# Reordering prob transposes, tile finishing and the last pass of a fused cross-attention and FFN kernel on one core

## The chip, the core and the metric

The kernel runs on 1 core of one Trainium2 chip. The metric is the device time of the whole program in microseconds; lower is better. Names of engines: PE is TensorE (PEld its weight loads), DVE VectorE, ACT ScalarE, POOL GpSimd, SP SyncE.

## What is computed

Two residual blocks on x (2 x 1024 x 256): cross-attention with a context of 77 rows and 8 heads, then an FFN whose weights come as integers with scales. All in float32.

```python
x = x + attn(layernorm(x), ctx)      # sim = q k^T / 8; softmax; @ v; @ Wo + bo
u = layernorm(x)
mu, var = mean(u), var(u)
h = (u - mu) * rsqrt(var + 1e-5) * gamma + beta
w1 = (fc1_q - 128) * fc1_scales      # 256 x 1024, by groups of 128 rows
w2 = (fc2_q - 128) * fc2_scales      # 1024 x 256
y = silu(h @ w1 + b1)
x = x + u + 0.5 * (y @ w2 + b2)
```

## The kernel before

The 2048 rows are 16 tiles of 128 rows, taken in pairs: 8 pairs, a = 0 to 7 (LAST is 7); j is the tile in a pair. Products in full precision are made of three matmuls each: every operand is split into a high part (_hi) and the rest (_lo), and PE adds hi x hi, hi x lo and lo x hi. So what PE reads has mostly gone through ACT (the _hi copy) and DVE or POOL (the _lo difference).

A prologue folds Wq and Wk into m, and Wv and Wo into vw, for both batches. Then work is pipelined over pairs. In the text "pass a" is the part of the loop with the index a: attention of pair a, FFN of pair a-1, and the end of the FFN of pair a-2. The steps of a pair, by the names of their helpers:

- scores(a, j) on PE, 12 matmuls each, into the double banks S0 and S1. DVE takes the maxima and subtracts them (score_maxima and subtract_maxima, together shift_scores), ACT takes the exponential, DVE sums and inverts (invert_sums), POOL multiplies (normalize).
- prob_transposes(a, j), five PE transposes into S1 (j = 0) and S0 (j = 1); ACT writes pT_hi (prob_hi), DVE pT_lo (prob_lo); attention_out(a, j), 15 matmuls each, into T0 and T1; DVE adds it to x_sb and takes the statistics (add_attention, mv2).
- rsqrt2(a) on POOL makes the second norm's factors out of mv2 of both tiles, in nine short instructions; DVE applies them (make_hn), PE transposes hn (h_transposes, four), ACT scales (scale_h, hT), DVE splits (split_h, hT_hi and hT_lo for each half c).
- fc1(a, p), p = 0 to 3, 12 matmuls each, into H1, H0, H1, H0. hidden(a, p) on ACT applies silu and writes y_hi; lower_y(a, p) writes y_lo, on POOL for all pairs but the last and on DVE there.
- fc2(a, j, blocks), three matmuls for each of 8 blocks m of the hidden width, into T0 or T1. For j = 0 each even m waits for lower_y(a, m // 2). finish_tile(a, j) on DVE adds half of it to x_sb, after add_b2(a) on POOL, which in turn needs residual(a) on ACT. SP stores the tile.

Every engine runs its own program in the order written, and waits on semaphores: filled counts a bank's fills, freed its releases. The order on each engine is written out by hand: on PE the list at L863 to L900, on DVE L647 to L671, on POOL L311 to L320, on ACT L457 to L476. The first fc1 of a pair waits until split_h has freed the bank of the transposes:

```python
if p == 0:
    wait_freed(pe, f"HT{f}")
```

Of the kernel before, what the change touches and what calls it, by code (L numbers as in the profile page):

```python
# [21 lines left out]
def build_program(nc, x, ctx_in, wq, wk, wv, wo, bo, gamma, beta, q1, s1, b1, q2, s2, b2, out):  # L22
# [6 lines left out]
    LAST = NA - 1  # L29
# [45 lines left out]
    with ExitStack() as stack:  # L75
# [118 lines left out]
        with nc.Block() as block:  # L194
# [38 lines left out]
            def _(pool):  # L233
# [23 lines left out]
                def rsqrt2(a):  # L257

                    o = a % 2
                    for j in range(UT):  # L260
                        pool.wait_ge(mv2_done, a * UT + j + 1)
                        nc.gpsimd.tensor_scalar(vars2[:, o, 1, j:j + 1], mv2[:, o, j, 1:2], 1.0 + EPS, EPS * EPS,
                                                ALU.mult, ALU.add).then_inc(vars2_done, 1)
                        pool.wait_ge(vars2_done, a * 3 + j + 1)
                        nc.gpsimd.tensor_tensor(rstd2[:, o, 1, j:j + 1], vars2[:, o, 1, j:j + 1], neg_half[:, 0:1],
                                                ALU.pow).then_inc(rstd2_done, 1)
                    nc.gpsimd.tensor_scalar(vars2[:, o, 0, :], mv2[:, o, :, 1], EPS, None, ALU.add).then_inc(vars2_done, 1)
                    pool.wait_ge(vars2_done, a * 3 + 3)
                    nc.gpsimd.tensor_tensor(rstd2[:, o, 0, :], vars2[:, o, 0, :], neg_half[:, 0:UT], ALU.pow).then_inc(res_rstd_done, 1)

                    pool.wait_ge(res_rstd_done, a + 1)
                    nc.gpsimd.tensor_scalar(res_scale[:, o, :], rstd2[:, o, 0, :], 1.0, None, ALU.add).then_inc(shift_done, 1)
                    nc.gpsimd.tensor_scalar(neg_rstd2[:, o, :], rstd2[:, o, 0, :], -1.0, None, ALU.mult).then_inc(neg_rstd_done, 1)
                    pool.wait_ge(neg_rstd_done, a + 1)
                    nc.gpsimd.tensor_tensor(res_shift[:, o, :], mv2[:, o, :, 0], neg_rstd2[:, o, :], ALU.mult).then_inc(shift_done, 1)
# [7 lines left out]
                def lower_y(f, p):  # L283
                    pool.wait_ge(y_hi_done, f * HP + p + 1)
                    two = slice(2 * p, 2 * p + 2)
                    nc.gpsimd.tensor_tensor(y_lo[:, two, :], y[:, two, :], f32(y_hi[:, two, :]), ALU.subtract).then_inc(y_lo_done, 1)  # L286
# [24 lines left out]
                for a in range(1, NA):  # L311
                    normalize(a, 0)
                    normalize(a, 1)
                    if a < LAST:
                        rsqrt1(a + 1)
                    for p in range(HP):
                        lower_y(a - 1, p)
                    rsqrt2(a)
                    add_b2(a - 1)
                add_b2(LAST)  # L320

# [1 line left out]
            def _(act):  # L323
# [44 lines left out]
                def prob_hi(a, j):  # L368
                    r = wait_filled(act, f"PT{a}.{j}")
                    nc.scalar.activation(flat(pT_hi[:, j, :, :]), r[:, 0:JC * P], ACT.Copy).then_inc(p_hi_done, 1)  # L370
# [15 lines left out]
                def hidden(f, p):  # L386
                    name = f"F1.{f}.{p}"
                    r = wait_filled(act, name)
                    if f:
                        act.wait_ge(y_lo_done, (f - 1) * HP + p + 1)  # L390
                    for q in range(2):
                        m = 2 * p + q
                        ins = nc.scalar.activation(y[:, m, :], r[:, q * W:(q + 1) * W], ACT.Silu, bias=b1_sb[:, m:m + 1])  # L393
                    ins.then_inc(freed[place[name][0]], 1)
                    wait_freed(act, name)
                    two = slice(2 * p, 2 * p + 2)
                    nc.scalar.activation(y_hi[:, two, :], y[:, two, :], ACT.Copy).then_inc(y_hi_done, 1)  # L397
# [59 lines left out]
                for a in range(2, NA):  # L457
                    exponential(a, 0)
                    scale_h(a - 1)
                    exponential(a, 1)  # L460
                    nc.scalar.activation(table_probe[:, :], neg_half[:, 0:1], ACT.Silu)
                    hidden(a - 1, 0)
                    hidden(a - 1, 1)
                    prob_hi(a, 0)
                    hidden(a - 1, 2)
                    prob_hi(a, 1)
                    hidden(a - 1, 3)
                    if a < LAST:
                        nc.scalar.activation(table_probe[:, :], neg_half[:, 0:1], ACT.Exp)
                        x_hi(a + 1)  # L470
                    residual(a - 1)
# [7 lines left out]
            def _(dve):  # L479
# [37 lines left out]
                def score_maxima(a, j):  # L517
                    name = f"S{a}.{j}"
                    s = wait_filled(dve, name)[:, :].rearrange("p (n c) -> p n c", n=2)[:, :, 0:HALF].rearrange("p n (h j) -> p n h j", j=J)
                    nc.vector.tensor_reduce(smax[:, j, :].rearrange("p (n h) -> p n h", n=2), s, AX_X, ALU.max).then_inc(max_done, 1)  # L520

                def subtract_maxima(a, j):
                    bank = place[f"S{a}.{j}"][0]
                    s = ps[bank][:, :].rearrange("p (n c) -> p n c", n=2)[:, :, 0:HALF].rearrange("p n (h j) -> p n h j", j=J)
                    mx = smax[:, j, :].rearrange("p (n h) -> p n h", n=2)
                    dve.wait_ge(max_done, a * UT + j + 1)
                    nc.vector.tensor_tensor(probs[:, j, 0:HJ].rearrange("p (n h j) -> p n h j", n=2, j=J), s,  # L527
                                            mx.unsqueeze(3).to_broadcast([P, 2, HEADS // 2, J]), ALU.subtract).then_inc(freed[bank], 1)
# [43 lines left out]
                def finish_tile(f, j):  # L572
                    name, n = f"F2.{f}.{j}", f * UT + j
                    r = wait_filled(dve, name)
                    dve.wait_ge(res_done, f + 1)
                    nc.vector.scalar_tensor_tensor(x_sb[:, n, :], r[:, 0:D], 0.5, x_sb[:, n, :], ALU.mult,
                                                   ALU.add).then_inc(freed[place[name][0]], 1)
# [68 lines left out]
                make_hn(1)  # L646
                for a in range(2, NA):  # L647
                    shift_scores(a, 0)
                    score_maxima(a, 1)
                    subtract_maxima(a, 1)  # L650
                    split_h(a - 1)
                    invert_sums(a, 0)
                    invert_sums(a, 1)
                    finish_tile(a - 2, 0)
                    finish_tile(a - 2, 1)
                    if a < LAST:
                        stats1(a + 1)
                    prob_lo(a, 0)
                    prob_lo(a, 1)
                    add_attention(a, 0)  # L660
                    add_attention(a, 1)
                    if a < LAST:
                        x_lo(a + 1)
                    make_hn(a)
                split_h(LAST)
                finish_tile(LAST - 1, 0)
                finish_tile(LAST - 1, 1)
                for p in range(HP):
                    lower_y(LAST, p)
# [4 lines left out]
            def _(pe):  # L674
# [189 lines left out]
                for a in range(2, LAST):  # L864
                    scores(a, 0)
                    scores(a, 1)
                    fc2(a - 2, 1, range(1))
                    h_transposes(a - 1)
                    fc2(a - 2, 1, range(1, M))
                    fc1(a - 1, 0)  # L870
                    fc1(a - 1, 1)
                    prob_transposes(a, 0)
                    fc1(a - 1, 2)
                    prob_transposes(a, 1)
                    fc1(a - 1, 3)
                    attention_out(a, 0)
                    attention_out(a, 1)
                    x_transposes(a + 1)
                    fc2(a - 1, 0, range(M if a < LAST - 1 else 5))
                scores(LAST, 0)  # L880
                scores(LAST, 1)
                fc2(LAST - 2, 0, range(5, M))
                h_transposes(LAST - 1)
                fc2(LAST - 2, 1)
                fc1(LAST - 1, 0)
                fc1(LAST - 1, 1)
                prob_transposes(LAST, 0)
                fc1(LAST - 1, 2)
                prob_transposes(LAST, 1)
                fc1(LAST - 1, 3)  # L890
                attention_out(LAST, 0)
                attention_out(LAST, 1)
                fc2(LAST - 1, 0)
                h_transposes(LAST)
                fc2(LAST - 1, 1)
                for p in range(HP):
                    fc1(LAST, p)
                for ms in (range(4), range(4, 6), range(6, M)):
# [27 lines left out]
```

## Time and profile before

| | us |
|---|---|
| median of 3 runs (193.2 to 193.64) | 193.51 |
| the profiled execution | 193.64 |
| its span, from the first to the last instruction | 191.9 |
| PE busy | 184.8 (96%) |
| DVE busy | 124.4 (65%) |
| ACT busy | 121.7 (63%) |
| POOL busy | 116.0 (60%) |
| share of PE in the chain that ended last | 85% |

The program's time is the span and 1.7 us around it. A timeline row has the start in us from the span's beginning, the duration, the engine, the line, the operation with output and inputs, how many instructions are merged, and in brackets the idle time before it and what ended that. Matmuls overlap, so a row's duration is longer than the distance to the next. The chain of waits goes back from the last instruction, at each step to what released it or to the instruction before it on its engine; the share of PE in it is in the table.

### The profile page before, as it was taken

Reading aid. Unit: us, or ns where it says so; the run is one execution under the profiler, and the core shown is the slowest. Engines: PE = TensorE matmul, PEld = TensorE weight load, DVE = VectorE, ACT = ScalarE, POOL = GpSimd, SP = SyncE. Lnnn points to the kernel's source line nnn. Section 1 sums busy time; section 2 is a strip of 40 time slices with the busy share of each in tenths; the row PEclk is TensorE's granted clock in tenths of the full one; section 3 lists DMA queues with packets and bytes.
Section 4 is the critical chain, followed back from the end, with each engine's and each line's share of the span. In section 5 each row is a group of like instructions: output and inputs, shape, how many; then the busy total and the mean of one; then the engine's idle time right before and its main releaser. Section 6 shows DMA issues by size and latency. Waiting matters only on the chain.

```text
span 191.9 us, 3879 instructions
## 1 busy us (share of the span) xinstructions
PE 184.8 (96%) x1502; PEld 181.4 (95%) x1502; DVE 124.4 (65%) x262; ACT 121.7 (63%) x227; POOL 116.0 (60%) x159
## 2 busy tenths in 40 slices
PE   6999989989899999999999999999999999999994
PEld 6989879789899999999999999999999999999894
DVE  0097997999969464964496558846693668165441
ACT  3157790499918981898378935895289717952580
POOL 5031997459983977098708962597449663768020
PEclk9999999999999999999999999999999999999999
DMA  6995793000000100010001000100001000100101
GB/s 168 318 406 148 219 388 110 2 0 4 2 0 0 58 0 0 3 55 0 3 0 55 3 0 0 33 29 0 0 19 40 0 3 0 55 3 0 55 3 55
DMA packets 9480, 10.72 MB, mean 56 GB/s; under 512 B 2268, under 2 KB 8183, under 8 KB 9335
## 3 DMA queue, kind: packets, MB, share of 16 engines
q1 hardware_dynamic: 8837, 9.70, 15.2%
q10 hardware_dynamic: 626, 0.79, 1.5%
q8 instruction: 12, 0.20, 0.4%
q14 instruction: 5, 0.04, 0.1%
HBM read 8.38 MB, written 2.10 MB: 55 GB/s over the span
## 4 chain that ended last, share of the span: by engine, by line
PE 85%; DVE 12%; issue 1%; ACT 0%; POOL 0%; POOLq 0%
PE T L801 22%; PE H L789 20%; PE S L756 13%; PE T L777 13%; PE S L763 4%; PE S L710 3%; PE S L688 2%; DVE w_lo L587 2%; PE T L740 2%; DVE hT_lo L569 1%; DVE q_sb L581 1%; PE H L740 1%; PE T L729 1%; PE T L695 1%; DVE smax L520 1%
## 5 line engine op out<-in xcount | busy, mean ns | idle before, releaser
L286 POOL TENSOR_TENSOR y_lo<-y,y_hi 128x512 fp32r<-128x512 f32 x28 | 37.5, 1363 | 3.0 <-ACT y_hi L397 2.9
L254 POOL TENSOR_TENSOR probs<-probs,rsum 128x616 f32<-128x616 f32 x16 | 19.1, 1218 | 32.3 <-DVE rsum L539 32.3
L789 PE MATMUL H<-hT_hi,w_hi 128*128 128x256 f32 x128 | 37.2, 291 | 1.2 <-issue 0.8
L801 PE MATMUL T<-w_hi,y_hi 128*128 128x256 f32 x128 | 36.8, 288 | 0.5 <-DVE w_lo L587 0.5
L801 PE MATMUL T<-w_lo,y_hi 128*128 128x256 f32 x128 | 35.7, 279 | 0.0
L801 PE MATMUL T<-w_hi,y_lo 128*128 128x256 f32 x128 | 35.7, 279 | 0.0
L789 PE MATMUL H<-hT_hi,w_lo 128*128 128x256 f32 x128 | 35.7, 279 | 0.0
L789 PE MATMUL H<-hT_lo,w_hi 128*128 128x256 f32 x128 | 35.6, 278 | 0.0
L393 ACT ACTIVATE y<-H,vec 128x256 f32<-128x256 f32 x64 | 26.6, 468 | 8.3 <-PE H L789 8.3
L366 ACT ACTIVATE probs<-probs,rstd 128x616 f32<-128x616 f32 x16 | 12.9, 807 | 27.4 <-DVE probs L527 27.4
L789 PEld LDWEIGHTS H<-hT_hi,w_hi 128*128 128x128 f32 x128 | 24.1, 188 | 1.8 <-issue 1.2
L544 DVE TENSOR_TENSOR pT_lo<-S,pT_hi 128x640 fp32r<-128x640 f32 x16 | 13.1, 824 | 18.9 <-ACT pT_hi L370 18.9
L801 PEld LDWEIGHTS T<-w_hi,y_hi 128*128 128x128 f32 x128 | 24.1, 188 | 0.7 <-DVE w_lo L587 0.7
L789 PEld LDWEIGHTS H<-hT_lo,w_hi 128*128 128x128 f32 x128 | 24.1, 189 | 0.0
L789 PEld LDWEIGHTS H<-hT_hi,w_lo 128*128 128x128 f32 x128 | 24.1, 188 | 0.0
L801 PEld LDWEIGHTS T<-w_lo,y_hi 128*128 128x128 f32 x128 | 24.1, 188 | 0.0
L801 PEld LDWEIGHTS T<-w_hi,y_lo 128*128 128x128 f32 x128 | 24.0, 188 | 0.0
L777 PE MATMUL T<-vw_hi,pT_hi 128*128 128x256 f32 x80 | 22.8, 285 | 0.0
L777 PE MATMUL T<-vw_hi,pT_lo 128*128 128x256 f32 x80 | 22.6, 283 | 0.0
L777 PE MATMUL T<-vw_lo,pT_hi 128*128 128x256 f32 x80 | 22.6, 282 | 0.0
L397 ACT ACTIVATE y_hi<-y 128x512 fp32r<-128x512 f32 x32 | 20.2, 633 | 1.0
L520 DVE TENSOR_REDUCE smax<-S 128x8 f32<-128x616 f32 x16 | 12.8, 799 | 12.4 <-PE S L756 11.9
(119 smaller groups left out, 461.3 us busy)
## 6 DMA issues: line engine op xcount, KB each, us to landing
q_sb<-in_L_ffn_fc_q SPq DMA_DIRECT2D x2, 1024.0 KB, 8.1
out_x<-x_sb SPq DMA_DIRECT2D x16, 128.0 KB, 1.8
x_sb<-in_x SPq DMA_DIRECT2D x7, 256.0 KB, 8.2
s_sb<-in_L_ffn_fc_scales SPq DMA_DIRECT2D x2, 512.0 KB, 11.4
s_sb<-in_L_ffn_fc_scales SPq DMA_DIRECT2D x1, 1024.0 KB, 7.8
wq_sb<-in_L_xattn_Wq SPq DMA_DIRECT2D x1, 512.0 KB, 5.7
wo_sb<-in_L_xattn_Wo SPq DMA_DIRECT2D x1, 512.0 KB, 8.2
wk_sb<-in_L_xattn_Wk ACTq DMA_DIRECT2D x1, 384.0 KB, 4.3
```

What stands on the lines that cost most here:

```text
L254: nc.gpsimd.tensor_tensor(p, p, rsum[:, j, :].unsqueeze(2).to_broadcast([P, HEADS, J]), ALU.mult).then_inc(norm_done, 1)
L286: nc.gpsimd.tensor_tensor(y_lo[:, two, :], y[:, two, :], f32(y_hi[:, two, :]), ALU.subtract).then_inc(y_lo_done, 1)
L366: nc.scalar.activation(probs[:, j, 0:HJ], probs[:, j, 0:HJ], ACT.Exp, scale=rstd1[:, t:t + 1]).then_inc(exp_done, 1)
L393: ins = nc.scalar.activation(y[:, m, :], r[:, q * W:(q + 1) * W], ACT.Silu, bias=b1_sb[:, m:m + 1])
L397: nc.scalar.activation(y_hi[:, two, :], y[:, two, :], ACT.Copy).then_inc(y_hi_done, 1)
L520: nc.vector.tensor_reduce(smax[:, j, :].rearrange("p (n h) -> p n h", n=2), s, AX_X, ALU.max).then_inc(max_done, 1)
L544: nc.vector.tensor_tensor(flat(pT_lo[:, j, :, :]), ps[bank][:, 0:JC * P], flat(f32(pT_hi[:, j, :, :])), ALU.subtract).then_inc(freed[bank], 1)
L756: ins = mm(o, xt[:, c, j * P:(j + 1) * P], m[:, b, c, h, :], start=n == 0, stop=n == len(steps) - 1)
L763: ins = nc.tensor.transpose(r[:, m * P:(m + 1) * P], probs[:, j, m * P:(m + 1) * P], ident[:, :])
L777: ins = mm(r[:, 0:D], p[:, j, m, :], v[:, b * JC + m, :], start=n == 0, stop=n == len(steps) - 1)
L789: ins = mm(r[:, q * W:(q + 1) * W], wt[:, c, m * P:(m + 1) * P], ht[:, c, :], start=i == 0, stop=i == len(steps) - 1)
L801: ins = mm(o, yt[:, m, j * P:(j + 1) * P], wt[:, m, :], start=m == 0 and i == 0, stop=m == M - 1 and i == 2)
```

## The change

Four things, all of them changes of order; every engine executes the same instructions as before.

1. Passes 2 to 6, PE: the two prob_transposes stand together after the second fc1 group; before, the third fc1 group stood between them. On ACT both prob_hi stand ahead of the third hidden.
2. Passes 2 to 6, DVE: finish_tile(a-2, 0) stands ahead of split_h(a-1) instead of behind invert_sums. (shift_scores is the same two calls as before.)
3. The fc2 of pair 5 ahead of the last scores has four blocks instead of five; the others follow the scores.
4. Pass 7 and after it: both prob_transposes stand after the first fc1 group and attention after the second, ahead of the third and fourth. fc2 of pair 6 is taken in pieces: blocks 0 to 3 of tile 0, 0 to 2 of tile 1, 4 to 7 of tile 0, h_transposes(7), then the rest of tile 1. On ACT both prob_hi stand ahead of the first hidden. On POOL rsqrt2(7) stands ahead of the third lower_y of pair 6 instead of behind the fourth. On DVE finish_tile(6, 0) stands ahead of split_h(7).

```diff
@@ POOL
                     for p in range(HP):
+                        if a == LAST and p == 2:
+                            rsqrt2(a)
                         lower_y(a - 1, p)
-                    rsqrt2(a)
+                    if a < LAST:
+                        rsqrt2(a)
                     add_b2(a - 1)
@@ ACT
                     nc.scalar.activation(table_probe[:, :], neg_half[:, 0:1], ACT.Silu)
+                    if a == LAST:
+                        prob_hi(a, 0)
+                        prob_hi(a, 1)
                     hidden(a - 1, 0)
                     hidden(a - 1, 1)
-                    prob_hi(a, 0)
+                    if a < LAST:
+                        prob_hi(a, 0)
+                        prob_hi(a, 1)
                     hidden(a - 1, 2)
-                    prob_hi(a, 1)
                     hidden(a - 1, 3)
@@ DVE
                     shift_scores(a, 0)
-                    score_maxima(a, 1)
-                    subtract_maxima(a, 1)
+                    shift_scores(a, 1)
+                    if a < LAST:
+                        finish_tile(a - 2, 0)
                     split_h(a - 1)
                     invert_sums(a, 0)
                     invert_sums(a, 1)
-                    finish_tile(a - 2, 0)
+                    if a == LAST:
+                        finish_tile(a - 2, 0)
                     finish_tile(a - 2, 1)
...
                     make_hn(a)
+                finish_tile(LAST - 1, 0)
                 split_h(LAST)
-                finish_tile(LAST - 1, 0)
                 finish_tile(LAST - 1, 1)
@@ PE
                     fc1(a - 1, 0)
                     fc1(a - 1, 1)
                     prob_transposes(a, 0)
+                    prob_transposes(a, 1)
                     fc1(a - 1, 2)
-                    prob_transposes(a, 1)
                     fc1(a - 1, 3)
                     attention_out(a, 0)
                     attention_out(a, 1)
                     x_transposes(a + 1)
-                    fc2(a - 1, 0, range(M if a < LAST - 1 else 5))
+                    fc2(a - 1, 0, range(M if a < LAST - 1 else M // 2))
                 scores(LAST, 0)
                 scores(LAST, 1)
-                fc2(LAST - 2, 0, range(5, M))
+                fc2(LAST - 2, 0, range(M // 2, M))
                 h_transposes(LAST - 1)
                 fc2(LAST - 2, 1)
                 fc1(LAST - 1, 0)
+                prob_transposes(LAST, 0)
+                prob_transposes(LAST, 1)
                 fc1(LAST - 1, 1)
-                prob_transposes(LAST, 0)
-                fc1(LAST - 1, 2)
-                prob_transposes(LAST, 1)
-                fc1(LAST - 1, 3)
                 attention_out(LAST, 0)
                 attention_out(LAST, 1)
-                fc2(LAST - 1, 0)
+                fc1(LAST - 1, 2)
+                fc1(LAST - 1, 3)
+                fc2(LAST - 1, 0, range(4))
+                fc2(LAST - 1, 1, range(3))
+                fc2(LAST - 1, 0, range(4, M))
                 h_transposes(LAST)
-                fc2(LAST - 1, 1)
+                fc2(LAST - 1, 1, range(3, M))
```

DVE in pass 6, before: scores of pair 6 (smax, probs), the split of hT, the sums, then the FFN results of pair 4 from the banks T0 and T1 (x_sb<-T0, x_sb<-T1).

```order
L527 TENSOR_TENSOR probs<-S1,smax 128x616
L567 CAST hT_hi<-hT 128x256
L569 TENSOR_TENSOR hT_lo<-hT,hT_hi 128x256
L567 CAST hT_hi<-hT 128x256
L569 TENSOR_TENSOR hT_lo<-hT,hT_hi 128x256
L536 TENSOR_REDUCE ssum<-probs 128x8
L539 RECIPROCAL rsum<-ssum 128x8
L536 TENSOR_REDUCE ssum<-probs 128x8
L539 RECIPROCAL rsum<-ssum 128x8
L576 SCALAR_TENSOR_TENSOR x_sb<-T0,x_sb 128x256
L576 SCALAR_TENSOR_TENSOR x_sb<-T1,x_sb 128x256
```

The same place now (line numbers are those of the changed file):

```order
L534 TENSOR_TENSOR probs<-S1,smax 128x616
L583 SCALAR_TENSOR_TENSOR x_sb<-T0,x_sb 128x256
L574 CAST hT_hi<-hT 128x256
L576 TENSOR_TENSOR hT_lo<-hT,hT_hi 128x256
L574 CAST hT_hi<-hT 128x256
L576 TENSOR_TENSOR hT_lo<-hT,hT_hi 128x256
L543 TENSOR_REDUCE ssum<-probs 128x8
L546 RECIPROCAL rsum<-ssum 128x8
L543 TENSOR_REDUCE ssum<-probs 128x8
L546 RECIPROCAL rsum<-ssum 128x8
L583 SCALAR_TENSOR_TENSOR x_sb<-T1,x_sb 128x256
```

The x_sb<-T0 instruction moved up over the split and both sums; x_sb<-T1 kept its place.

POOL in pass 7, before: the four y_lo differences of pair 6, rsqrt2(7) (vars2 to res_shift), then add_b2 of pairs 6 and 7.

```order
L286 TENSOR_TENSOR y_lo<-y,y_hi 128x512 x4
L262 TENSOR_SCALAR vars2<-mv2 128x1
L265 TENSOR_TENSOR rstd2<-vars2,neg_half 128x1
L262 TENSOR_SCALAR vars2<-mv2 128x1
L265 TENSOR_TENSOR rstd2<-vars2,neg_half 128x1
L267 TENSOR_SCALAR vars2<-mv2 128x2
L269 TENSOR_TENSOR rstd2<-vars2,neg_half 128x2
L272 TENSOR_SCALAR res_scale<-rstd2 128x2
L273 TENSOR_SCALAR neg_rstd2<-rstd2 128x2
L275 TENSOR_TENSOR res_shift<-mv2,neg_rstd2 128x2
L280 TENSOR_TENSOR x_sb<-x_sb,b2_half 128x512 x2
```

The same place now:

```order
L286 TENSOR_TENSOR y_lo<-y,y_hi 128x512 x2
L262 TENSOR_SCALAR vars2<-mv2 128x1
L265 TENSOR_TENSOR rstd2<-vars2,neg_half 128x1
L262 TENSOR_SCALAR vars2<-mv2 128x1
L265 TENSOR_TENSOR rstd2<-vars2,neg_half 128x1
L267 TENSOR_SCALAR vars2<-mv2 128x2
L269 TENSOR_TENSOR rstd2<-vars2,neg_half 128x2
L272 TENSOR_SCALAR res_scale<-rstd2 128x2
L273 TENSOR_SCALAR neg_rstd2<-rstd2 128x2
L275 TENSOR_TENSOR res_shift<-mv2,neg_rstd2 128x2
L286 TENSOR_TENSOR y_lo<-y,y_hi 128x512 x2
L280 TENSOR_TENSOR x_sb<-x_sb,b2_half 128x512 x2
```

The nine instructions of rsqrt2(7) moved up over two of the four y_lo differences.

## Rows read from the trace of the kernel before

**Rows 1.** The page's slices: granted PE clock in each fortieth, tenths of full speed.

```profile
PEclk9999999999999999999999999999999999999999
```

**Rows 2.** Chain of waits: start us, us, engine, line; scores of passes 5, 6.

```profile
114.09 3.39 PE S L756 x24
...
134.26 3.39 PE S L756 x24
```

**Rows 3.** Timeline of DVE, pass 6: first and last operation of the split.

```profile
139.24 0.28 DVE L567 CAST hT_hi<-hT 128x256 fp32r<-128x256 f32 x1
...
140.23 0.43 DVE L569 TENSOR_TENSOR hT_lo<-hT,hT_hi 128x256 fp32r<-128x256 f32 x1
```

**Rows 4.** Timeline of PE's weight loads, pass 6: fc2, fc1, transposes of probabilities, fc1.

```profile
140.53 0.19 PEld L801 LDWEIGHTS T<-w_hi,y_lo 128*128 128x128 f32 x1
140.71 0.19 PEld L789 LDWEIGHTS H<-hT_hi,w_hi 128*128 128x128 f32 x1
...
143.54 0.57 PEld L763 LDWEIGHTS S<-ident,probs 128*128 128x128 f32 x5
144.08 0.19 PEld L789 LDWEIGHTS H<-hT_hi,w_hi 128*128 128x128 f32 x1
```

**Rows 5.** Timeline of DVE, pass 6: both finish_tile and what follows them.

```profile
142.41 0.72 DVE L576 SCALAR_TENSOR_TENSOR x_sb<-T,x_sb 128x256 f32<-128x256 f32 x2
143.05 0.42 DVE L483 BATCH_NORM_STATS2 bn<-x_sb 128x6 f32<-128x256 f32 x1
```

**Rows 6.** Timeline of POOL: the prologue and passes 2, 6 and 7.

```profile
23.36 1.23 POOL L254 TENSOR_TENSOR probs<-probs,rsum 128x616 f32<-128x616 f32 x1
...
60.99 2.39 POOL L254 TENSOR_TENSOR probs<-probs,rsum 128x616 f32<-128x616 f32 x2 [2.89 <-DVE rsum L539]
...
141.68 2.39 POOL L254 TENSOR_TENSOR probs<-probs,rsum 128x616 f32<-128x616 f32 x2 [5.21 <-DVE rsum L539]
...
145.28 3.80 POOL L286 TENSOR_TENSOR y_lo<-y,y_hi 128x512 fp32r<-128x512 f32 x3
...
161.41 1.22 POOL L254 TENSOR_TENSOR probs<-probs,rsum 128x616 f32<-128x616 f32 x1 [4.66 <-DVE rsum L539]
...
175.81 1.29 POOL L280 TENSOR_TENSOR x_sb<-x_sb,b_half 128x512 f32<-128x512 f32 x1
```

**Rows 7.** Timeline of PE's weight loads: first transposes of probabilities, prologue and pass 2.

```profile
24.65 0.53 PEld L763 LDWEIGHTS S<-ident,probs 128*128 128x128 f32 x5 [0.81 <-issue]
...
62.77 0.57 PEld L763 LDWEIGHTS S<-ident,probs 128*128 128x128 f32 x5
```

**Rows 8.** Timeline of DVE, end of pass 6: xT_lo for the last scores.

```profile
152.36 0.69 DVE L515 TENSOR_TENSOR xT_lo<-S,xT_hi 128x512 fp32r<-128x512 f32 x1
```

**Rows 9.** Timeline of PE's weight loads, pass 7: first scores, second fc1 group.

```profile
153.16 0.19 PEld L756 LDWEIGHTS S<-m_hi,xT_hi 128*128 128x128 f32 x1
...
162.29 0.19 PEld L789 LDWEIGHTS H<-hT_hi,w_hi 128*128 128x128 f32 x1
```

**Rows 10.** Timeline of PE's weight loads, last part: fc2, h_transposes(7), fc2, fc1(7).

```profile
171.16 0.19 PEld L801 LDWEIGHTS T<-w_hi,y_hi 128*128 128x128 f32 x1
...
173.88 0.19 PEld L801 LDWEIGHTS T<-w_hi,y_lo 128*128 128x128 f32 x1
174.21 0.42 PEld L710 LDWEIGHTS S<-ident,hn 128*128 128x128 f32 x4
...
177.30 0.19 PEld L801 LDWEIGHTS T<-w_hi,y_lo 128*128 128x128 f32 x1
178.11 0.19 PEld L789 LDWEIGHTS H<-hT_hi,w_hi 128*128 128x128 f32 x1 [0.62 <-DVE hT_lo L569]
```

**Rows 11.** Timeline of DVE, last part: the first half of the split of hT(7).

```profile
175.50 0.29 DVE L567 CAST hT_hi<-hT 128x256 fp32r<-128x256 f32 x1 [1.35 <-ACT hT L375]
175.83 1.56 DVE L569 TENSOR_TENSOR hT_lo<-hT,hT_hi 128x256 fp32r<-128x256 f32 x1
```

**Rows 12.** The page's costliest groups, columns as named there: pT_lo, busy us and mean ns.

```profile
L544 DVE TENSOR_TENSOR pT_lo<-S,pT_hi 128x640 fp32r<-128x640 f32 x16 | 13.1, 824 | 18.9 <-ACT pT_hi L370 18.9
```

## The prediction, made before the changed kernel was run

> **What bounds the kernel now.** I read the slices first: TensorE (PE) is busy nearly throughout and its granted clock is full in every slice [rows 1]. Then the chain of waits in order of time: in the passes it names only PE lines, and one pass lasts 20.17 us, from 114.09 to 134.26 [rows 2]. So PE's own sequence is the time, and any edit that makes PE wait is paid in full, since no engine behind it can give that back. The question for a pure reordering is therefore how much slack stands behind each wait of PE. I read that from the starts of the weight loads (PEld), since a load carries the wait: a load that starts as soon as the one before allows (0.12 us for these matmuls) had slack; one that starts 0.05 us after another engine's last piece of work had none.
>
> The decisive finding is in pass 6 (a = 6). VectorE (DVE) splits the transposed hidden rows: hT_hi at 139.24, the last hT_lo from 140.23 for 0.43 us, so to 140.66 [rows 3]. PE's last fc2 load is at 140.53, so fc1 could load at 140.65; it loads at 140.71 [rows 4], 0.05 us after hT_lo. The chain calls this PE work, yet PE is already released by DVE, with a wait of 0.06 us. I found the same 0.05 us in all five passes a = 2 to 6: DVE and PE finish together, and every added DVE operation ahead of that split delays PE by its whole length. DVE itself has no gap there: its four score operations and the split stand back to back.
>
> **The change, part by part.** No instruction is added or removed; nothing but positions move, so each term is a wait made or removed. No DMA is moved; only the condition of the even output stores comes earlier, which nobody waits for.
>
> *finish_tile ahead of split_h, passes 2 to 6.* Its inputs are long there (bank T0 was filled in the pass before, and POOL added b2 at its end), so it runs at once. Two of them take from 142.41 to 143.05 until the next operation starts [rows 5]: 0.32 us each; I take 0.33, since the hand-over to what follows is part of it. The split, PE's first fc1 load and the sums of the exponentials all come 0.33 us later. No cover exists [rows 3, 4]. 5 x 0.33 = **+1.65**. Bounds: 0 if DVE had slack that I do not see, 0.42 (its whole duration) a pass, so 2.1. I take the pitch, because the operations behind it follow at once. In pass 7 the order stays as it was.
>
> *Both probability transposes together, passes 2 to 6.* The second set now stands five transposes behind the first. In pass 6 the first load is at 143.54 and what follows five transposes loads at 144.08 [rows 4]. GpSimd (POOL) normalizes both tiles from 141.68 for 2.39 us, to 144.07 [rows 6]. The price of the hand-over from POOL to PE I take from the prologue: normalize of the first tile runs from 23.36 for 1.23, to 24.59 [rows 6], and the waiting transposes load at 24.65 [rows 7]: 0.06 to 0.07 us. The second set can start at 144.14: a wait of 0.06. In pass 2 it is 60.99 + 2.39 + 0.07 = 63.45 [rows 6] against 62.77 + 0.54 = 63.31 [rows 7]: 0.14. Both sides of this race start from the same split, so the 0.33 cancels in it. The three passes between lie in the same span; five times the mean of 0.10 is **+0.5**. Bounds 0 and 0.7. Joining them saves nothing on PE: the 0.54 us are five transposes at 0.11 each, with no cost of switching in them that a second set could share. ScalarE takes both pT_hi before the third hidden group; PE needs pT_lo only at attention, over 1 us later, so that hides.
>
> *Four instead of five hidden blocks of fc2 ahead of the last scores.* xT_lo runs from 152.36 for 0.69, to 153.05 [rows 8], so the scores can load at 153.10. Before they load at 153.16 [rows 9]. Without three fc2 matmuls (0.34 us) PE arrives at 152.82: **+0.28**. The 0.34 us of work itself comes back behind the scores. Bounds 0.2 and 0.35.
>
> *Pass 7, transposes after one fc1 group instead of two.* PE reaches that place at 162.29 [rows 9]. POOL normalizes from 161.41, the first tile in 1.22 us, both in 2.39 as in pass 6 [rows 6]: the first is ready at 162.63 + 0.07 = 162.70, the second at 163.80 + 0.07 = 163.87. Waits: 0.41 for the first set; the second could start 0.54 later at 163.24 and waits 0.63. **+1.04**. Its inputs do not come earlier with it: the split waits there for hT of the same h_transposes, which also pace PE. Bounds 0.8 and 1.2. ScalarE then takes pT_hi twice before the hidden groups, so attention is not late: between the first set and attention PE has a wait of 0.63, five transposes (0.54) and an fc1 group (1.4), 2.6 us, and pT_lo lasts 0.82 [rows 12] behind a pT_hi of about the same. Bank H1 is free long before fc1's third group, which now follows attention.
>
> *POOL: rsqrt2(7) between lower_y(6,1) and lower_y(6,2).* Before, PE leaves attention with the fc2 load at 171.16 [rows 10], and POOL is through rsqrt2 at 175.81, where add_b2 starts [rows 6]: 4.65 us later. rsqrt2 hangs on the statistics of that same attention, so this distance stays. The third y_lo now starts there, takes 1.27 (three in 3.80 [rows 6]), and PE may use it at 4.65 + 1.28 + 0.07 = 6.00. PE needs it after 24 fc1 matmuls (2.76) and 21 of fc2 (21 x 0.118 = 2.47), at 5.23: 0.77 of waiting. Six matmuls (0.71) later, at 6.71, it needs the fourth, ready at 7.26: 0.55. **+1.31**. Bounds: 0.3, if the statistics come earlier or POOL's short steps are shorter, and 1.7.
>
> *h_transposes(7) and the split of the last pass.* Before, the transposes load at 174.21 where the load before (173.88) allows 174.01 [rows 10]: they waited 0.2 for hn. Now hn is ready far ahead: **-0.20**. Before, fc1(7) loads at 178.11, the last fc2 load being at 177.30 [rows 10], so it waits 0.69. Its cause is visible: hT_lo takes 1.56 us at 175.83 instead of 0.43 [rows 11], and add_b2 on POOL runs from 175.81 for 1.29 [rows 6]; hT_lo ends 0.29 after it. In the new order add_b2 follows the fourth y_lo and is over by about 0.9 us before the split starts, so the split takes its normal 1.42 (139.24 to 140.66 [rows 3]). From hT_hi at 175.50 [rows 11] that would be 176.92, and fc1 at 176.98. But the fc2 behind the transposes has 15 matmuls instead of 24, and ends 9 x 0.118 = 1.06 earlier, at 177.42 - 1.06 = 176.36. Wait 0.62 instead of 0.69: **-0.07**. finish_tile(6,0), now ahead of this split, fits between add_b2 and hT. Of the clash the Trainium skill says, in SBUF — State Buffer, section "SBUF: two separate sides", that VectorE with two SBUF inputs and GpSimd share one pair of ports as an exclusive lock, held for the whole instruction by whoever starts first. By that rule the trace agrees (a start 0.02 us later, blocked for the whole add_b2), and the 1.56 us ends once add_b2 is out of the way; a reading without it is the third rival below.
>
> **The sum.** 1.65 + 0.5 + 0.28 + 1.04 + 1.31 - 0.20 - 0.07 = +4.51 us. The profiled execution took 193.64 us with a span of 191.9, so 198.15; it is 0.13 over the median of 193.51, so against the median I predict **198.0**.
>
> **Rivals.**
> Slack in the loop: if finish_tile does not push the split (DVE waits for something there that the profile hides), 1.65 falls away: 196.4. Against it: five passes with the same 0.05 us from hT_lo to the load. 10%.
> POOL early: rsqrt2 does not hold back y_lo, as POOL's short operations are rough in a profile; 1.3 falls away: 196.7. For it: several of them wait on each other, not on work. 10%.
> The slow hT_lo stays: if it is not add_b2 but the place in the program that makes the 1.56, the split costs 1.13 more behind a shorter fc2: 199.1. Against it: the same instruction takes 0.43 in each pass where POOL is idle. 8%.
> The faster side: the last pass is what counts and attention earlier pays. Its mechanism is POOL's add_b2 off the split and hn ready before its transposes: at most 0.69 + 0.20 = 0.89, so 192.6. It decides only if fewer than 0.89 us of new waits arise, that is, if the loop's edge of 0.05 us and the 1.04 of pass 7 both vanish. 3%.
> Nothing to measure: new waits and the 0.89 cancel: 193.5. 2%.
> Forecast as summed: 67%.
>
> **How the numbers follow.** A measurement of this kernel tells 0.2% (0.4 us) from no change. Faster 3%, same 2%, slower 95%. The range reaches down to the second rival and up to the third, and takes in the bounds of the large terms around the forecast: 196.6 to 199.3. The first rival, the faster and the unmeasurable case stay outside, 15% together.
>
> **What would show it.** In the profile after: VectorE's x_sb<-T operation before hT_hi in passes 2 to 6 and a pass of about 20.6 us instead of 20.17; PE weight loads waiting 0.4 us for hT_lo; in pass 7 two waits for normalize of 0.4 and 0.6 us; two waits of fc2 for POOL's y_lo of 0.8 and 0.55; hT_lo of the last pass at 0.43 us. The prediction is wrong in its largest term if passes 2 to 6 still take 20.2 us.

## The result and the profile after

The changed kernel takes 197.69 us (median of 4 runs, 197.23 to 197.94) against 193.35 for the kernel before (median of 4, three of them the runs of the table above): a ratio of 1.0231 with a 95% interval of 1.0204 to 1.0259, so 4.34 us slower by the medians and 3.9 to 5.0 by the interval. 198.0 was predicted, in a range of 196.6 to 199.3.

The profiled execution has a span of 195.8 us against 191.9. PE's granted clock is again full in every slice, and no engine does more work; what grew is PE's waiting. The list of the changed kernel's waits by engine and line (us in total, how many, longest) has four kinds that answer to the steps of the prediction. "issue" in it means that the profile names no releaser.

```profile
PEld H L798 <- DVE hT_lo L576: 2.1, 6, 0.5
...
PEld T L810 <- POOL y_lo L286: 1.2, 2, 0.7
...
PEld S L772 <- POOL probs L254: 1.0, 2, 0.6
...
PEld S L765 <- issue: 0.3, 1, 0.3
```

Before, the first of these was a single wait, that of fc1(7) [rows 10], and the other three did not exist. Five of the six waits for hT_lo are in passes 2 to 6. The changed kernel's DVE timeline in pass 6, which answers to [rows 3]:

```profile
139.83 0.80 DVE L534 TENSOR_TENSOR probs<-S,smax 128x616 f32<-128x616 f32 x1
140.55 0.41 DVE L583 SCALAR_TENSOR_TENSOR x_sb<-T,x_sb 128x256 f32<-128x256 f32 x1
140.88 0.28 DVE L574 CAST hT_hi<-hT 128x256 fp32r<-128x256 f32 x1
...
141.86 0.43 DVE L576 TENSOR_TENSOR hT_lo<-hT,hT_hi 128x256 fp32r<-128x256 f32 x1
```

The x_sb<-T instruction is finish_tile. It runs the moment the scores are through, and hT_hi follows its start by 0.33 us. hT_lo ends at 142.29. The weight loads of the same pass, which answer to [rows 4]:

```profile
141.83 0.19 PEld L810 LDWEIGHTS T<-w_hi,y_lo 128*128 128x128 f32 x1
142.34 0.19 PEld L798 LDWEIGHTS H<-hT_hi,w_hi 128*128 128x128 f32 x1 [0.32 <-DVE hT_lo L576]
...
145.17 1.11 PEld L772 LDWEIGHTS S<-ident,probs 128*128 128x128 f32 x10
146.25 0.19 PEld L798 LDWEIGHTS H<-hT_hi,w_hi 128*128 128x128 f32 x1
```

fc1 loads 0.05 us after hT_lo, as before, but PE had been free from 141.95 on. From the first load of the scores (135.28) to that of fc1 it is now 7.06 us; before it was 6.73.

Pass 7 and the end, in the weight loads of the changed kernel:

```profile
154.37 0.19 PEld L810 LDWEIGHTS T<-w_hi,y_lo 128*128 128x128 f32 x1
154.86 0.19 PEld L765 LDWEIGHTS S<-m_hi,xT_hi 128*128 128x128 f32 x1 [0.31 <-issue]
...
164.22 0.19 PEld L798 LDWEIGHTS H<-hT_hi,w_lo 128*128 128x128 f32 x1
164.73 0.53 PEld L772 LDWEIGHTS S<-ident,probs 128*128 128x128 f32 x5 [0.32 <-POOL probs L254]
165.91 0.53 PEld L772 LDWEIGHTS S<-ident,probs 128*128 128x128 f32 x5 [0.65 <-POOL probs L254]
...
177.33 0.19 PEld L810 LDWEIGHTS T<-w_hi,y_hi 128*128 128x128 f32 x1 [0.72 <-POOL y_lo L286]
...
178.57 0.19 PEld L810 LDWEIGHTS T<-w_hi,y_hi 128*128 128x128 f32 x1 [0.47 <-POOL y_lo L286]
...
181.36 0.19 PEld L810 LDWEIGHTS T<-w_hi,y_lo 128*128 128x128 f32 x1
182.09 0.19 PEld L798 LDWEIGHTS H<-hT_hi,w_hi 128*128 128x128 f32 x1 [0.55 <-DVE hT_lo L576]
```

In order: the scores wait for xT_lo, both sets of transposes for normalize, fc2 twice for POOL's y_lo, and fc1(7) for the split. The row of the scores names no releaser; DVE's xT_lo shows it:

```profile
154.05 0.69 DVE L522 TENSOR_TENSOR xT_lo<-S,xT_hi 128x512 fp32r<-128x512 f32 x1
```

It ends at 154.74, and the scores load 0.12 us later; in the kernel before it was 0.11 [rows 8, 9].

The changed kernel's POOL and DVE timelines at the end answer to the last of [rows 6] and to [rows 11]:

```profile
176.00 2.52 POOL L286 TENSOR_TENSOR y_lo<-y,y_hi 128x512 fp32r<-128x512 f32 x2
178.48 1.30 POOL L280 TENSOR_TENSOR x_sb<-x_sb,b_half 128x512 f32<-128x512 f32 x1
```

```profile
180.62 0.29 DVE L574 CAST hT_hi<-hT 128x256 fp32r<-128x256 f32 x1 [0.31 <-ACT hT L378]
180.95 0.43 DVE L576 TENSOR_TENSOR hT_lo<-hT,hT_hi 128x256 fp32r<-128x256 f32 x1
```

add_b2 is over at 179.78, before the split, and hT_lo takes 0.43 us instead of 1.56.

### The profile page after: what moved, and what is told of

The parts are those of the page before. It is cut to its first block, busy times and chain, and to the rows that moved or that the text cites. A ratio compares the mean times of both kernels' runs of the same rounds, so it can differ in the third digit from the quotient of the medians.

```text
span 195.8 us, 3879 instructions
## 1 busy us (share of the span) xinstructions
PE 186.8 (95%) x1502; PEld 180.5 (92%) x1502; DVE 122.9 (63%) x262; ACT 122.0 (62%) x227; POOL 116.3 (59%) x159
## 4 chain that ended last, share of the span: by engine, by line
PE 68%; DVE 18%; DMA 4%; POOL 4%; issue 4%; ACT 1%; SPq 0%
PE H L798 19%; PE S L765 13%; PE T L786 13%; PE T L810 11%; DMA wv_sb<-in_L_xattn_Wv 4%; PE S L772 4%; DVE hT_lo L576 4%; DVE smax L527 3%; DVE w_lo L594 2%; DVE hT_hi L574 2%; PE S L719 2%; PE T L749 2%; DVE x_sb L583 1%; POOL y_lo L286 1%; POOL probs L254 1%
## 5 line engine op out<-in xcount | busy, mean ns | idle before, releaser
L551 DVE TENSOR_TENSOR pT_lo<-S,pT_hi 128x640 fp32r<-128x640 f32 x16 | 12.6, 821 | 12.5 <-ACT pT_hi L373 12.5
```

The costliest lines, as they stand in the source:

```text
L551: nc.vector.tensor_tensor(flat(pT_lo[:, j, :, :]), ps[bank][:, 0:JC * P], flat(f32(pT_hi[:, j, :, :])), ALU.subtract).then_inc(freed[bank], 1)
```

## The experiments

Four of the runs (finish_tile, pass 7, both sets of transposes, four blocks) put one part of the change each into the kernel before. The prologues of the profiles end up to 0.6 us apart (see the last section), so I read each effect from distances inside a profile and set the timing beside it.

### finish_tile ahead of the split, alone

```diff
+                    if a < LAST:
+                        finish_tile(a - 2, 0)
                     split_h(a - 1)
                     invert_sums(a, 0)
                     invert_sums(a, 1)
-                    finish_tile(a - 2, 0)
+                    if a == LAST:
+                        finish_tile(a - 2, 0)
                     finish_tile(a - 2, 1)
```

> The kernel before with only the second part of the change: finish_tile(a-2, 0) ahead of split_h(a-1) in passes 2 to 6. My theory (VectorE's split releases the first fc1 with no slack, so the inserted operation is paid in full): fc1's first weight load comes 0.33 us later in each of five passes, +1.65 us in all, 195.0 against 193.35. The rival (the split has slack that the profile does not show): no change, 193.35. In the trace the load of fc1 waits about 0.4 us for hT_lo and a pass lasts 20.5 us, under the rival 20.17.

Measured: 194.75 us, ratio 1.0078 (1.0056 to 1.0101), which is 1.1 to 2.0 us. In pass 6 of this kernel's weight loads:

```profile
141.35 0.19 PEld L804 LDWEIGHTS T<-w_hi,y_lo 128*128 128x128 f32 x1
141.87 0.18 PEld L792 LDWEIGHTS H<-hT_hi,w_hi 128*128 128x128 f32 x1 [0.32 <-DVE hT_lo L569]
```

The gap of 0.52 us between the two loads was 0.18 before, and passes 3 to 5 last 20.48 to 20.50 us instead of 20.16 to 20.18. The split had no slack.

### More of DVE's work ahead of the split

```diff
+                    if a < LAST:
+                        finish_tile(a - 2, 0)
+                        stats1(a + 1)
                     split_h(a - 1)
...
-                    if a < LAST:
-                        stats1(a + 1)
```

> The kernel before with more of VectorE's work ahead of the split in passes 2 to 6: finish_tile(a-2, 0) and stats1(a+1), four statistics operations, together 1.41 us from the first start to the next operation (0.33 and 1.08). If VectorE's split sets PE's pace, each pass grows by all of it, 5 x 1.41 = +7.0 us, four times the effect of finish_tile alone. If the loss of finish_tile had another cause (its bank, its read of x_sb), the statistics add nothing and it stays at +1.65.

Measured, in a single execution: 199.55 us, 6.5 above the kernel before. This kernel's loads in pass 6:

```profile
145.22 0.19 PEld L803 LDWEIGHTS T<-w_hi,y_lo 128*128 128x128 f32 x1
146.78 0.19 PEld L791 LDWEIGHTS H<-hT_hi,w_hi 128*128 128x128 f32 x1 [1.37 <-DVE hT_lo L569]
```

The gap is 1.56 us, 1.38 more than before, for 1.41 us of inserted work; the statistics neither touch a PE bank nor wait for anything there. So it is the time on DVE that counts, not which operation it is. Its passes 2 to 5 last 21.5 to 21.6 us, and five times 1.38 is 6.9; that the time shows 6.5 goes together with a prologue 0.76 us shorter than in the profile before.

### The new pass 7, alone

The edit is the fourth part of the change, whose diff stands ahead of the prediction.

> The kernel before with only the fourth part: the new order of pass 7 and the end, on all engines; passes 2 to 6 and the fc2 of pair 5 as before. My theory: two waits for normalize (1.0 us together) and two for POOL's y_lo (1.25) are made, 0.2 at h_transposes and 0.05 at fc1(7) go: +2.0 us, 195.4. The rival (attention earlier in the last pass pays, the waits come only with the late loop): at most 0.89 us faster, 192.5.

Measured: 195.72 us, ratio 1.0134 (1.0117 to 1.0151), 2.3 to 2.9 us slower. The same waits are there with passes 2 to 6 untouched:

```profile
PEld T L809 <- POOL y_lo L286: 1.2, 2, 0.7
...
PEld S L771 <- POOL probs L254: 1.0, 2, 0.6
...
PEld H L797 <- DVE hT_lo L577: 0.6, 1, 0.6
```

By distances between first loads, fc1(6) to attention grew by 1.0 us, attention to h_transposes(7) by 1.2, and the end gave back 0.2: the 2.0 expected. From the first scores of pass 2 to fc1(7) the two profiles differ by 2.02 us (126.84 against 124.82). The timing is some 0.3 us above that even at its lower bound, and the profile shows where: in fc1(7) and fc2(7), behind the last edit. The end of the chain of waits, in the kernel before and in this one:

```profile
178.11 5.71 PE H L789 x48
183.82 5.45 PE T L801 x48
```

```profile
179.81 5.92 PE H L797 x48
185.73 5.67 PE T L809 x48
```

The same matmuls took 0.21 and 0.22 us longer, and from the first load of fc1(7) to the end of the span it is 14.16 us instead of 13.74. With these 0.42 the profiles differ by 2.44 behind their prologues, which lies in the timing's 2.3 to 2.9; the last section takes this up. The rival, a gain from earlier attention, is refuted.

### Both sets of transposes together, alone

```diff
                     prob_transposes(a, 0)
+                    prob_transposes(a, 1)
                     fc1(a - 1, 2)
-                    prob_transposes(a, 1)
                     fc1(a - 1, 3)
```

and on ACT both prob_hi ahead of hidden(a-1, 2), for passes 2 to 6.

> The kernel before with only the first part: both prob_transposes together in passes 2 to 6, and both prob_hi ahead of the third hidden. As I put it in the prediction: the second set waits for normalize 0.06 to 0.14 us a pass, +0.5. After the trace of the changed kernel, where the block of ten lasts 1.08 to 1.17 us instead of twice 0.53: +0.3 or less. The rival (joining saves the switch between transposes and matmuls, here 0.02 to 0.03 us at each set): 0.1 us faster. All three are near what a timing can tell, so the trace decides.

Measured: 193.37 us against 193.23, ratio 1.0002 (0.9972 to 1.0033): the timing can't tell it from nothing. The chain of waits of this kernel has, in the five passes,

```profile
63.00 1.09 PE S L766 x10
...
83.22 1.17 PE S L766 x10
...
103.52 1.09 PE S L766 x10
...
123.67 1.17 PE S L766 x10
...
143.89 1.17 PE S L766 x10
```

Two blocks of ten take 1.09, hardly more than twice five transposes; in the other three passes the second set waited 0.08 us longer. That is 0.25 us in this kernel. In the changed kernel two of the five blocks were that long, 0.2 us. What decides between the two is taken up behind the table of the terms.

### Four blocks instead of five, alone

```diff
-                    fc2(a - 1, 0, range(M if a < LAST - 1 else 5))
+                    fc2(a - 1, 0, range(M if a < LAST - 1 else 4))
...
-                fc2(LAST - 2, 0, range(5, M))
+                fc2(LAST - 2, 0, range(4, M))
```

> The kernel before with only the third part: four instead of five blocks of fc2(5) ahead of the last scores. My theory: the scores wait for xT_lo, their first load about 0.3 us after the place that PE could reach, +0.28 to +0.39, and nothing gives it back: 193.7. The rival (the later part of pass 7 has slack in front of fc1(6), which swallows it): 193.35, with the start of fc1(6) where it was.

Measured: 193.43 us, ratio 1.0014 (0.9995 to 1.0032), which agrees with 0.3 us and can't exclude zero. The loads show it:

```profile
152.51 0.19 PEld L801 LDWEIGHTS T<-w_hi,y_lo 128*128 128x128 f32 x1
153.00 0.19 PEld L756 LDWEIGHTS S<-m_hi,xT_hi 128*128 128x128 f32 x1 [0.30 <-issue]
```

A gap of 0.49 where it was 0.15. From the scores to fc1(6) it is then 8.07 us instead of 7.72, the three matmuls that moved: nothing gives the 0.34 back.

### rsqrt2(7) cut in two, in the changed kernel

```diff
                         if a == LAST and p == 2:
-                            rsqrt2(a)
+                            rsqrt2(a, (0,))
                         lower_y(a - 1, p)
...
                     add_b2(a - 1)
+                    if a == LAST:
+                        rsqrt2(a, (1,))
```

Part 0 is the four operations behind which hn waits, part 1 the five for the residual.

> The changed kernel with rsqrt2(7) cut in two on POOL: the four operations that hn needs stay ahead of the third lower_y of pair 6, the five for the residual go behind add_b2(6). Theory: PE waited 1.24 us for y_lo because these five short operations (about 2.1 us) stood ahead of it; then the third y_lo is bound by y_hi instead, PE waits 0.1 us, h_transposes(7) comes 1.15 us earlier and the whole kernel is 1.0 to 1.2 us faster than the changed one, 196.6 against 197.69. Rival: it is not POOL's order but attention, which comes late: no change, 197.7.

Measured: 196.40 us, ratio to the kernel before 1.0171 (1.0150 to 1.0191), where the whole change has 1.0231: about 1.2 us back. The third y_lo starts at 174.87 behind y_hi, and from attention's end to h_transposes(7) PE needs 6.75 us instead of 7.88, by the first loads. So five operations on two columns each cost PE 1.1 us, merely by where they stood on POOL.

### Can the kernel before be improved? add_b2 off the split

Two waits in the kernel before are real losses: 0.69 us at fc1(7) and 0.20 at h_transposes(7) [rows 10]. The first attempt moves add_b2(6) between the two parts of rsqrt2(7):

```diff
-                    rsqrt2(a)
+                    rsqrt2(a, (0,) if a == LAST else (0, 1))
                     add_b2(a - 1)
+                    if a == LAST:
+                        rsqrt2(a, (1,))
```

> The kernel before with one move on POOL: add_b2(6) between the four operations of rsqrt2(7) that hn needs and the five for the residual, about 2.1 us earlier. Theory (the hT_lo of 1.56 us was blocked by add_b2): add_b2 ends before the first hT_lo, which takes 0.43; fc1(7) is then released at once, 0.69 us earlier, 192.65. Rival (that hT_lo is slow for its place in the program): hT_lo stays at 1.56 and the time at 193.35. By the lock of the Trainium skill, SBUF - State Buffer, section on two separate sides, a third thing can happen, that add_b2 takes the ports ahead of the second hn; then hn comes 1.3 us later and the gain is lost.

Measured: 193.54 us, ratio 1.0025 (1.0010 to 1.0040), slower by 0.2 to 0.8 us where 0.69 of gain was expected. Its POOL and DVE timelines say why:

```profile
172.66 0.55 POOL L264 TENSOR_TENSOR rstd<-vars,neg_half 128x1 f32<-128x1 f32 x1
173.17 1.27 POOL L281 TENSOR_TENSOR x_sb<-x_sb,b_half 128x512 f32<-128x512 f32 x1
```

```profile
173.24 1.48 DVE L563 SCALAR_TENSOR_TENSOR hn<-x_sb,mv,rstd 128x256 f32<-128x256 f32 x1 [0.72 <-POOL rstd L264]
176.07 0.29 DVE L570 CAST hT_hi<-hT 128x256 fp32r<-128x256 f32 x1 [1.35 <-ACT hT L378]
176.40 0.43 DVE L572 TENSOR_TENSOR hT_lo<-hT,hT_hi 128x256 fp32r<-128x256 f32 x1
```

hT_lo is at 0.43 us, so its 1.56 was indeed add_b2's doing. But add_b2 now started 0.07 us ahead of the second hn, and hn, otherwise 0.48, took 1.48: it ended 0.28 us after add_b2, as hT_lo had done before. h_transposes(7) waited 1.2 us for it, where it had waited 0.2. From the first fc2 load behind attention to the first of fc1(7) it is 7.26 us instead of 6.95: 0.69 gained, 1.0 lost. I had named this outcome in the expectation, as what the exclusive port lock in the Trainium skill (SBUF — State Buffer, "SBUF: two separate sides") would allow, and it is the one that came.

A block of fc2 ahead of the transposes:

```diff
                 fc2(LAST - 1, 0)
+                fc2(LAST - 1, 1, range(1))
                 h_transposes(LAST)
-                fc2(LAST - 1, 1)
+                fc2(LAST - 1, 1, range(1, M))
```

> The same, and one block (three matmuls, 0.35 us) of fc2(6, 1) moved ahead of h_transposes(7). Theory: it covers the 0.20 us for which the transposes waited for hn, and 21 matmuls (2.47 us) still cover the split of 2.4 us: both waits of the last part are gone, 0.89 us faster than before, 192.45. Rival (the cover behind is short): the gain of the run without the block, 0.69, stays as it is or falls.

Measured: 193.35 us, ratio 1.0009 (0.9996 to 1.0022). The block filled 0.34 us of the new wait for hn, and no more: the same distance is 6.92 us. The expectation rested on an hn that was not blocked, and fell with it.

The second attempt lets hn start first. The first of the five short operations on POOL goes ahead of add_b2:

```diff
-                    nc.gpsimd.tensor_scalar(vars2[:, o, 0, :], mv2[:, o, :, 1], EPS, None, ALU.add).then_inc(vars2_done, 1)
+                    if 0 in parts:
+                        nc.gpsimd.tensor_scalar(vars2[:, o, 0, :], mv2[:, o, :, 1], EPS, None, ALU.add).then_inc(vars2_done, 1)
+                    if 1 not in parts:
+                        return
```

> As add_b2_in_between, but with add_b2(6) one instruction later on POOL: behind the first of the five short operations (128x2), which itself stands still until the second hn is done. There add_b2 ran 0.07 us ahead of hn and hn took 1.48 us. Theory (one pair of ports, held by the first to start): now hn starts first and takes 0.48, add_b2 runs from about 0.1 us behind hn's end for 1.29 and ends 0.2 us ahead of the first hT_lo, which takes 0.43. Both clashes are gone: fc1(7) 0.69 us earlier than before, 192.4 against 193.07. Rival (moving add_b2 only ever moves the loss): no change, 193.1 to 193.5.

> The same, and one block of fc2(6, 1) ahead of h_transposes(7). Theory: the 0.20 us in which the transposes waited for hn go too, and the 21 matmuls behind them still cover the split: 0.89 us faster than before, 192.2. Rival (the transposes come later by the block, and so does the split, which PE then waits for): the gain stays at 0.69 or less.

Measured: without the block 192.97 us, ratio 0.9988 (0.9972 to 1.0004); with it 192.57, ratio 0.9975 (0.9961 to 0.9988), faster than the kernel before by 0.2 to 0.8 us, in medians 0.5. Both traces have every operation as expected. The version with the block, on DVE and on POOL:

```profile
172.77 0.48 DVE L564 SCALAR_TENSOR_TENSOR hn<-x_sb,mv,rstd 128x256 f32<-128x256 f32 x1 [0.72 <-POOL rstd L264]
...
175.12 0.43 DVE L573 TENSOR_TENSOR hT_lo<-hT,hT_hi 128x256 fp32r<-128x256 f32 x1
```

```profile
172.82 0.52 POOL L267 TENSOR_SCALAR vars<-mv 128x2 f32<-128x2 f32 x1
173.31 1.28 POOL L282 TENSOR_TENSOR x_sb<-x_sb,b_half 128x512 f32<-128x512 f32 x1
```

The loads of the same kernel:

```profile
173.33 0.19 PEld L805 LDWEIGHTS T<-w_hi,y_lo 128*128 128x128 f32 x1
173.46 0.46 PEld L714 LDWEIGHTS S<-ident,hn 128*128 128x128 f32 x4
...
176.24 0.19 PEld L805 LDWEIGHTS T<-w_hi,y_lo 128*128 128x128 f32 x1
176.36 0.19 PEld L793 LDWEIGHTS H<-hT_hi,w_hi 128*128 128x128 f32 x1
```

Both waits are gone: 0.13 and 0.12 us are the distances without one. By the loads the gain is 0.84 us: from the first fc2 load behind attention to the first of fc1(7) it was 6.95 us before (171.16 to 178.11), and is 6.11 now (170.25 to 176.36). Without the block the same distance is 6.26 us, so 0.69 less than before, just as expected. The timing of the version with the block gives about half of the 0.89 expected. In its profiled execution the rest is visible: fc1(7) again took 5.65 us for its 48 matmuls, and from its first load to the end of the span it is 14.18 us instead of 13.74, so 0.44 of the 0.84 were lost again behind the edit. Why the version without the block shows so little in its timing stays open: its profiled execution had the shorter end (13.77 us) and was, at 192.38, the fastest of its twelve.

## Why the prediction was right, and where a size was off

The terms, measured as distances between first weight loads of the two profiles:

| step | predicted us | measured us |
|---|---|---|
| finish_tile ahead of the split, five passes | +1.65 | +1.67 (0.32 to 0.35 each) |
| transposes together, five passes | +0.5 | +0.2 |
| four blocks ahead of the scores | +0.28 | +0.34 |
| transposes after one fc1 group | +1.04 | +1.0 |
| rsqrt2(7) ahead of y_lo | +1.31 | +1.24 |
| h_transposes(7) no longer waits | -0.20 | -0.20 |
| fc1(7) after the split | -0.07 | -0.08 |
| sum | +4.51 | +4.17 |

From the start of the span to fc1(7) the two profiles differ by 3.98 us: the sum, less 0.32 by which this execution's prologue happened to be shorter, and 0.13 more in matmuls that ran a little slower. The timing's interval, 3.9 to 5.0 us, takes in the predicted sum and the measured one alike; it is the distances that tell the terms apart. The account of the second term rests on two more rows of the changed kernel in pass 6, normalize of both tiles on POOL and the second set of transposes by itself:

```profile
143.31 2.40 POOL L254 TENSOR_TENSOR probs<-probs,rsum 128x616 f32<-128x616 f32 x2 [5.54 <-DVE rsum L546]
```

```profile
145.75 0.53 PEld L772 LDWEIGHTS S<-ident,probs 128*128 128x128 f32 x5
```

- **The edge in the loop.** That PE's work in the chain was already released by DVE was the step on which most hung, and both runs on it bear it out: 0.33 us and 1.41 us of DVE work put ahead of the split came out at PE as 0.34 and 1.38 a pass. The first rival, slack in the loop, is refuted.
- **Transposes together.** The mechanism was right and the term was mis-sized. POOL releases the second set in all five passes, in pass 6 of the changed kernel too, where no row names a wait: it loads about 0.05 us after normalize has ended, as in the other four passes. The forecast had 0.07, from one case in the prologue, and so charged 0.06 for pass 6, where the block of ten is only 0.01 us longer than two sets of five. What it did not foresee is that the wait hangs on the fc1 groups ahead: in the fifteen passes of three kernels with joined sets, the block of ten takes 1.15 to 1.18 us where the 24 matmuls before it took 2.74 to 2.76, and 1.08 where they took 2.84. PE then arrives later and waits that much less. Against twice 0.53 us the five blocks of the changed kernel are longer by 0.2 us, those of the run with the transposes alone by 0.3, and those of the run with rsqrt2(7) cut, which has the same passes 2 to 6, by 0.4. So 0.5 was too large by 0.1 to 0.3, depending on the execution; with 0.2 the forecast's sum would have been 4.2.
- **Four blocks ahead of the scores.** This one was 0.06 short. The forecast let the scores load 0.05 us after xT_lo; in both kernels it is 0.11 to 0.12 [rows 8, 9]. So PE was already held back by xT_lo before, by 0.03 us, and the whole 0.34 of three matmuls was paid.
- **Pass 7.** Two waits for normalize of 0.4 and 0.6 and two for y_lo of 0.8 and 0.55 were forecast; the distances give 0.38 and 0.6, and 1.24 for the last two together. The second rival, POOL early, is refuted by the cut of rsqrt2(7), which returned 1.1 us.
- **The slow hT_lo.** The prediction read it as add_b2 in the way. In all seven kernels in which add_b2 is clear of the split the first hT_lo takes 0.42 or 0.43, and where the overlap moved to hn the slow operation is hn. The third rival is refuted.
- **The faster side.** The mechanism is real, and the changed kernel has both of its parts (hn early, no clash). It was worth 0.28 us there, since the shorter fc2 behind the transposes used up the rest, and it stood against 4.4 us of new waits. Taken alone, with one block of fc2 ahead of the transposes, it makes a kernel faster than the one before, by 0.2 to 0.8 us.

## What to carry to other kernels

An engine that is busy without a gap may still be released by another at every turn: compare the end of what it needs with the start of its load, and treat a distance of one hand-over (here 0.05 us) as no slack at all. Work that nobody waits for, like the five short operations of rsqrt2(7) or a finish_tile, costs by what is queued behind it, so place it behind the last step that someone waits for. When two engines' operations block each other, moving one of them moves the clash to its new neighbour, and which of the two starts first decides who pays.

## What the runs showed of the hardware

- **The clash works both ways.** hn on DVE took 1.48 us when add_b2 had started 0.07 us ahead of it, and 0.48 when it was first. In that second case POOL's 128x2 operation, which started 0.05 us behind hn, took 0.52 us. In the first, the same operation (line 268 there) started when hn had 0.20 us to go and took 0.28. Both times it ended 0.08 us after hn. In the run with rsqrt2(7) cut, where hn was long over, it took 0.23.
- **Matmuls have two paces at full granted clock.** 24 matmuls of fc1 in a row, from the first load to the next step's, take 2.76 us in pass 5 of the kernel before and 2.83 in pass 6; every such row in the twelve profiles takes 2.73 to 2.76 or 2.82 to 2.84. fc1(7), 48 matmuls, took 5.44 to 5.46 us in nine of the profiles and 5.64 or 5.65 in three. fc2(7) behind it went the same way, so that the end, from fc1(7)'s first load on, takes 13.74 to 13.77 us in the nine and 14.16 to 14.18 in the three. Both values occur with a wait ahead of fc1(7) and without one. What sets the pace stays open, and so does how many of the timed executions had which; 0.4 us at the end is enough to blur experiments on half a microsecond.
- **The prologue wanders.** The first scores of pass 2 load at 53.29 us in the profile before and between 52.38 and 53.19 in the others, before any of the edits takes effect. This is why effects under half a microsecond were read inside one profile.
